# A graph network kernel: windows of 80 instead of 128 target nodes, accumulators cleared on ScalarE, and the steps at the ends of both layers in another order

## The chip, the cores and the metric

The kernel runs on 1 core of one Trainium2 chip. The metric is the device time of one execution in microseconds (us), as a median of several runs.

## What is computed

There are N = 6250 nodes with 128 features each and E = 106250 edges, sorted by their target node `dst`. Two layers follow one another, each closed by a residual and a layer norm. Cut to what matters:

```python
# layer 0
msg = concat([x[src], edge]) @ W_msg.T + b_msg
h   = segment_sum(msg, dst, N) / deg
x   = layernorm(x + relu(concat([x, h]) @ W_app.T + b_app))
# layer 1
h   = relu(concat([x[src], x[dst]]) @ W1 + b1)
w   = sigmoid(h @ W2 + b2)
agg = segment_sum(w * x[src], dst, N)
out = layernorm(x + layernorm(x + agg) * gamma + beta)
```

## The kernel before, in words

**Groups.** The edges are cut into G = 104 groups of 1024, each held as 8 tiles of 128 edges. Since the edges are sorted by target, one group touches a short run of nodes. `W` = 128 (line 43) is the width of the window of nodes that a group may touch, beginning at `base`, the smallest target of the group. The kernel counts at run time whether all groups fit in their windows, and takes the function `windowed` if so, the function `general`, which goes through every window, if not (line 1212). Four groups are in flight: `SLOTS` = 4 buffers of every kind, and a *turn* is four groups, so there are 26 turns.

**Layer 0, per group.** GpSimd (POOL) fetches the 1024 rows `x[src]` with 8 indirect DMAs (`gather_x`, line 205), and waits for `agg0` of the group four back before it overwrites the buffer. VectorE (DVE) builds 8 one-hot matrices `S`, 128 edges by W nodes in f32, by comparing an iota with `rel` = dst - base (line 663). TensorE (PE) multiplies the edge features and then the gathered rows, as stationary operands, by `S` as the moving one (line 696), and counts the edges of each node with a one-column stationary operand (line 567). VectorE adds the three windows from PSUM to `acc_x`, `acc_e` and `acc_deg` in SBUF (`sums`, line 562), where nodes lie along the free axis. So W is the number of moving columns of lines 696, 567 and 910, and the width of the one-hots of lines 663 and 862 and of the additions of line 562.

**Layer 0, per turn.** 242 nodes (a *pair* of blocks of BN = 121) are finished behind the groups: ScalarE (ACT) cuts them out of the accumulators (`act_cut0`), PE multiplies by the weights (`pe_x0`, `pe_products0`, `pe_mix0`), VectorE makes the layer norm (`dve_sum0`, `dve_norm0`), PE transposes the result (`pe_turn0`) and multiplies it by both halves of W1 (`pe_pq0`): P, which belongs to the source and goes with the new x into the DRAM tensor `table`, and Q, which belongs to the target and is split in three bf16 parts (`dve_parts0`) for the DRAM tensor `q_parts`. ScalarE issues both stores (`act_store0`, lines 497 and 499), and both count on the one semaphore `tab_out`.

**Layer 1, per group.** POOL waits for all of `tab_out` (`tables_stored`) and then gathers rows of `table` (line 805, 8 per group, again with four buffers, `agg1`). SP loads the row `rel_bc`, broadcast to all partitions, and the window of `q_parts` (lines 778 and 763). VectorE builds a transposed one-hot `ST` in bf16 in one instruction of 1024 elements per partition (line 834), whose partitions are the nodes of the window. PE adds the gathered P (line 897) and `ST` times the three parts of Q (line 899: `ST` is stationary, the window lies along the rows, the moving operand has 128 columns). VectorE makes the logits (line 580), ScalarE the sigmoid (line 586), VectorE the weighted one-hots (`weigh`, line 862), PE the weighted sum (line 910), VectorE the addition to `acc_x`. Pairs are finished in three VectorE phases, `dve_first1`, `dve_second1`, `dve_third1`, of which the second and third run one turn later.

**Order.** The order on each engine is written out by hand in `step`, and semaphores tie the engines. After the last turn the last two pairs (24 and 25) are finished, partly after the last group. The prologue is a block of its own, closed by a synchronisation of all engines and the branch; in it POOL already gathers the first `EARLY` = 2 groups, VectorE clears `acc_x` (line 252) and ScalarE copies the zeros to `acc_e` and `acc_deg` (lines 301, 302). Between the layers VectorE clears `acc_x` again (line 868).

Of the kernel before, what the change touches and what calls it, by code (L numbers as in the profile page):

```python
# [31 lines left out]
P = 128  # L32
# [8 lines left out]
EARLY = 2  # L41
PEELED = 3
W = 128
# [35 lines left out]
def build(nc, x, src, dst, edge, w_msg, b_msg, w_app, b_app, w1, b1, w2, b2, gamma, beta, out):  # L79
# [11 lines left out]
    with ctx:  # L91
# [29 lines left out]
        b2_col = sb("b2_col", [P, 1])  # L121
        dst_nat = sb("dst_nat", [G, GE], I32)
# [60 lines left out]
        ps_side = bank("ps_side")  # L183


        ld_dst, ld_par, memset_ok, iota_ok, acc_zero = (sem(n) for n in ("ld_dst", "ld_par", "memset_ok", "iota_ok", "acc_zero"))
# [8 lines left out]
        q_split, ln0, ln1, tab_out = (sem(n) for n in ("q_split", "ln0", "ln1", "tab_out"))  # L195
# [16 lines left out]
        with pro as block:  # L212
            @block.sync
            def _(sp):
# [17 lines left out]
                sp.wait_ge(rel_out, DMA)  # L232
# [14 lines left out]
            def _(dve):  # L247
                nc.vector.memset(dst_nat[:, :], N - 1).then_inc(memset_ok, 1)
# [3 lines left out]
                nc.vector.memset(acc_x[:, :], 0.0).then_inc(acc_zero, 1)  # L252
# [46 lines left out]
            def _(act):  # L299
                act.wait_ge(acc_zero, 1)  # L300
                nc.scalar.copy(acc_e[:, :], acc_x[:, :])
                nc.scalar.copy(acc_deg[:, :], acc_x[0:1, :])
# [98 lines left out]
        def pe_products0(pe, t):  # L401

            pe.wait_ge(cut, t + 1)
            if there(t - 1):
                pe.wait_ge(parts, t)
            hs = ps4[0][:, 0:PN]
            nc.tensor.matmul(hs, waT, n_x[:, :], start=True, stop=False)  # L407
            nc.tensor.matmul(hs, wbT, n_e[:, :], start=False, stop=False)
            nc.tensor.matmul(hs, b_msg_row, n_deg[:, :], start=False, stop=True).then_inc(prod, 1)  # L409

        def act_products0(act, t):
            act.wait_ge(prod, t + 1)
            nc.scalar.copy(turned[:, 0:PN], ps4[0][:, 0:PN]).then_inc(prod_cp, 1)
# [30 lines left out]
        def dve_norm0(dve, t):  # L444

            at = LN0_STEPS * t
            if there(t - 1):
                dve.wait_ge(tab_out, 2 * DMA * t)
# [15 lines left out]
        def pe_pq0(pe, t):  # L464
# [4 lines left out]
            for v in range(2):  # L469
                x1_v, cols = x1T[:, BN * v:BN * (v + 1)], slice(v * D, (v + 1) * D)  # L470
                nc.tensor.matmul(ps4[0][0:BN, cols], x1_v, w1_sb[:, D:2 * D], start=True, stop=True)
                nc.tensor.matmul(ps4[3][0:BN, cols], x1_v, w1_sb[:, 0:D], start=True, stop=False)
                last = nc.tensor.matmul(ps4[3][0:BN, cols], ones[0:1, 0:BN], b1_row, start=False, stop=True)  # L473
            last.then_inc(pq, 1)

        def dve_parts0(dve, t):
# [4 lines left out]
            if there(t - 1):  # L481
                dve.wait_ge(tab_out, 2 * DMA * t)
# [8 lines left out]
        def act_store0(act, t):  # L491
            act.wait_ge(pq, t + 1)
            if there(t - 1):
                act.wait_ge(tab_out, 2 * DMA * t)
# [4 lines left out]
            act.dma_start(pair_rows(q_parts, t), q_blk[:, :, :]).then_inc(tab_out, DMA)  # L499
# [71 lines left out]
        def tables_stored(eng):  # L571
            eng.wait_ge(tab_out, PAIRS * 2 * DMA)
# [16 lines left out]
        def windowed():  # L589
# [51 lines left out]
            def dve_layer0(dve):  # L641
# [51 lines left out]
            def pe_layer0(pe):  # L693
# [7 lines left out]
                def step(i, u):  # L701
                    g = SLOTS * i + u
                    if u == 0 and there(i - 2):
                        pe_pq0(pe, i - 2)
                    if u == 2 and there(i - 1):
                        pe_x0(pe, i - 1)
                        pe_products0(pe, i - 1)
# [5 lines left out]
                    counted(u, ps_agg[u % 2])  # L713
                    if u == 2 and there(i - 1):
# [13 lines left out]
                pe_pq0(pe, PAIRS - 2)  # L728
# [510 lines left out]
```

## Time and profile before

| what | value |
|---|---|
| median of 3 runs | 2180.88 us (2177.29 to 2185.48) |
| the profiled execution | 2181.52 us, its span 2179.9 us |
| POOL busy | 1600.4 us, 73% of the span |
| PE busy | 1561.1 us, 72% |
| VectorE busy | 1155.1 us, 53% |
| ScalarE busy | 119.3 us, 5% |
| mean granted TensorE clock | 0.82 of full speed |
| chain that ended last | POOL 46%, PE 20%, issue 19%, DMA 10% |

The chain of waits is followed back from the last instruction to what released it. "Issue" is time in which an engine waited for nothing that the profile shows. The span is measured from the first to the last instruction; 1.6 us of the execution lie outside it.

### The profile page before, as it was taken

The numbers are of one execution on the slowest core, as the hardware profiler recorded it, in microseconds if no ns is written. First come the engines' busy times: TensorE is split into PE (matmuls) and PEld (weight loads), VectorE is DVE, ScalarE is ACT, GpSimd is POOL, SyncE is SP. The second block draws the span as 40 slices with busy tenths as digits, with TensorE's granted clock in tenths as the row PEclk, the third lists the DMA queues.
The fourth block names the chain that finished last, engine by engine and source line by source line (L and its number), as shares of the span: only waits on it lengthen the run. The fifth ranks groups of instructions, "written<-read, shape, count | busy, mean of one in ns | idle before, by whom it ended". The sixth has DMA issues, their size and how long they took to land.

```text
span 2179.9 us, 39824 instructions
## 1 busy us (share of the span) xinstructions
PE 1561.1 (72%) x11036; PEld 1401.5 (64%) x11036; DVE 1155.1 (53%) x5823; ACT 119.3 (5%) x320; POOL 1600.4 (73%) x1672
## 2 busy tenths in 40 slices
PE   4666877887787788678747767667677677776764
PEld 3656766666666677567546666666666666666764
DVE  4344434434434434444345666576666666666666
ACT  2000000000000000000000000000000000000000
POOL 7777777777777777777377777777777777777772
PEclk9898688778778768886778888888888888888887
DMA  3443443434434434444255555555555555555551
GB/s 119 120 121 113 121 120 112 131 111 119 124 111 124 119 111 128 115 120 114 62 138 142 149 148 146 146 147 145 146 147 143 144 150 146 143 145 146 148 139 51
DMA packets 190044, 279.28 MB, mean 128 GB/s; under 512 B 78061, under 2 KB 123268, under 8 KB 190005
## 3 DMA queue, kind: packets, MB, share of 16 engines
q0 software_dynamic: 66560, 163.68, 27.4%
q1 hardware_dynamic: 103752, 100.66, 15.7%
q10 hardware_dynamic: 19693, 14.48, 2.3%
q8 instruction: 16, 0.26, 0.0%
q14 instruction: 23, 0.19, 0.0%
HBM read 263.98 MB, written 14.69 MB: 128 GB/s over the span
## 4 chain that ended last, share of the span: by engine, by line
POOL 46%; PE 20%; issue 19%; DMA 10%; DVE 1%; POOLq 0%; SPq 0%; ACT 0%; DVEq 0%; ACTq 0%
POOL ring L205 27%; POOL ring L805 19%; PE ps L897 7%; DMA ring<-table,src_slot 7%; PE ps_agg L696 5%; PE ps L899 4%; DMA ring<-in_x_dram,src_slot 2%; PE ps_agg L910 2%; DMA x_blk<-in_x_dram 1%; PE ps L392 0%; DVE S L862 0%; PE ps L393 0%; PE ps_agg L567 0%; PE ps L407 0%; PE ps L409 0%
## 5 line engine op out<-in xcount | busy, mean ns | idle before, releaser
L805 POOL DMA_INDIRECT ring<-table,src_slot x832 | 798.4, 960 | 285.9 <-issue 246.1
L205 POOL DMA_INDIRECT ring<-in_x_dram,src_slot x832 | 801.1, 963 | 257.8 <-issue 252.4
L897 PE MATMUL ps<-ring,ident 128*128 128x128 f32 x1664 | 484.3, 383 | 293.7 <-DMA ring<-table,src_slot 265.4
L696 PE MATMUL ps_agg<-S,ring 128*128 128x128 f32 x3328 | 521.5, 326 | 216.6 <-DMA ring<-in_x_dram,src_slot 210.9
L696 PEld LDWEIGHTS ps_agg<-S,ring 128*128 128x128 f32 x3328 | 490.3, 236 | 245.5 <-DMA ring<-in_x_dram,src_slot 223.1
L897 PEld LDWEIGHTS ps<-ring,ident 128*128 128x128 f32 x1664 | 345.3, 257 | 311.3 <-issue 222.3
L899 PE MATMUL ps<-q_win,ST 128*128 128x128 bf16 x2496 | 347.0, 261 | 0.0
L580 DVE SCALAR_TENSOR_TENSOR act_out<-ps,bcast 128x128 f32<-128x128 f32 x832 | 190.3, 286 | 254.3 <-PE ps L899 253.7
L899 PEld LDWEIGHTS ps<-q_win,ST 128*128 128x128 bf16 x2496 | 269.2, 122 | 28.9
L562 DVE TENSOR_TENSOR acc_x<-acc_x,ps_agg 128x128 f32 x208 | 60.0, 288 | 355.2 <-PE ps_agg L696 229.0
L862 DVE TENSOR_SCALAR S<-iota_w,rel,weight 128x128 f32<-128x128 f32 x832 | 223.4, 362 | 6.0 <-ACT weight L586 4.6
L910 PE MATMUL ps_agg<-S,ring 128*128 128x128 f32 x1664 | 209.7, 279 | 3.4 <-DVE S L862 3.4
L910 PEld LDWEIGHTS ps_agg<-S,ring 128*128 128x128 f32 x1664 | 195.2, 193 | 3.6 <-DVE S L862 3.6
L663 DVE TENSOR_SCALAR S<-iota_w,rel 128x128 f32<-128x128 f32 x832 | 177.2, 301 | 9.9
L429 DVE TENSOR_SCALAR deg_max<-ps 121x2 f32<-121x2 f32 x26 | 4.1, 159 | 186.2 <-PE ps L421 186.2
L586 ACT ACTIVATE weight<-logit,b_col 128x8 f32<-128x8 f32 x104 | 31.3, 301 | 973.8 <-DVE act_out L580 973.8
L483 DVE CAST q_blk<-ps 121x256 bf16<-121x256 f32 x26 | 11.0, 423 | 118.9 <-PE ps L473 118.9
L580 DVE DVE_READ_ACCUMULATOR act_out<-ps,bcast 128x1 f32 x832 | 68.6, 82 | 0.0
L567 PE MATMUL ps_agg<-S,onesb 128*1 128x128 bf16 x832 | 68.2, 227 | 0.0
L567 PEld LDWEIGHTS ps_agg<-S,onesb 128*1 128x1 bf16 x832 | 47.7, 85 | 14.3 <-issue 3.8
L834 DVE TENSOR_SCALAR ST<-rel_bc,iota_p 128x1024 bf16<-128x1024 bf16 x104 | 50.4, 485 | 0.0
L350 DVE SCALAR_TENSOR_TENSOR root<-newton,root 121x2 f32<-121x2 f32 x234 | 38.4, 164 | 8.1
(112 smaller groups left out, 1025.2 us busy)
## 6 DMA issues: line engine op xcount, KB each, us to landing
ring<-in_edge_attr_dram SPq DMA_DIRECT2D x103, 512.0 KB, 3.5
rel_bc<-rel_rows SPq DMA_DIRECT2D x104, 256.0 KB, 3.5
ring<-in_x_dram,src_slot POOLq DMA_INDIRECT x832
ring<-table,src_slot POOLq DMA_INDIRECT x832
q_win<-q_parts SPq DMA_DIRECT2D x104, 96.0 KB, 2.1
table<-tab_blk ACTq DMA_DIRECT2D x26, 242.0 KB
q_parts<-q_blk ACTq DMA_DIRECT2D x26, 181.5 KB
src_slot<-in_src_dram SPq DMA_DIRECT2D x206, 4.0 KB, 1.7
```

What stands on the lines that cost most here:

```text
L205: nc.gpsimd.indirect_dma_start(out=ring[:, u, j * D:(j + 1) * D], out_offset=None, in_=x, in_offset=bass.IndirectOffsetOnAxis(ap=src_slot[ ...
L562: return nc.vector.tensor_tensor(into[:, bass.ds(at, W)], into[:, bass.ds(at, W)], psum_cols, ALU.add)
L567: last = nc.tensor.matmul(psum[0:1, 2 * W:3 * W], onesb[:, 0:1], S_top[:, u, j, 1:2 * W:2], start=j == 0, stop=j == TILES - 1)
L580: last = nc.vector.scalar_tensor_tensor(act_out[:, j, :], cols, 0.0, w2_bc, ALU.max, ALU.mult, accum_out=logit[:, u, j:j + 1])
L663: last = nc.vector.tensor_scalar(S[:, u, j, :], iota_w[:, :], rel[:, bass.ds(TILES * g + j, 1)], None, ALU.is_equal)
L696: last = nc.tensor.matmul(ps_agg[u % 2][:, at:at + W], ring[:, u, lhs_at + j * D:lhs_at + (j + 1) * D], S[:, u, j, :], start=j == 0, stop= ...
L805: nc.gpsimd.indirect_dma_start(out=ring[:, u, 2 * j * D:2 * (j + 1) * D], out_offset=None, in_=table, in_offset=bass.IndirectOffsetOnAxis( ...
L834: nc.vector.tensor_scalar(ST[:, u, :, :].rearrange("w j p -> w (j p)"), rel_bc[:, u, :], iota_p[:, 0:1], None, ALU.is_equal).then_inc(st_r ...
L862: last = nc.vector.tensor_scalar(S[:, u, j, :], iota_w[:, :], rel[:, bass.ds(TILES * g + j, 1)], weight[:, u, j:j + 1], ALU.is_equal, ALU. ...
L897: nc.tensor.matmul(cols, ident[:, :], ring[:, u, (2 * j + 1) * D:(2 * j + 2) * D], start=True, stop=False)
L899: last = nc.tensor.matmul(cols, ST[:, u, j, :], q_win[:, u, k * D:(k + 1) * D], start=False, stop=k == 2)
L910: last = nc.tensor.matmul(ps_agg[u % 2][:, 0:W], ring[:, u, 2 * j * D:(2 * j + 1) * D], S[:, u, j, :], start=j == 0, stop=j == TILES - 1)
```

## The change

It sets W to 80 and EARLY to 3. A small tile `zero` (128x128) is set by VectorE, and ScalarE fills all three accumulators from it, broadcast. In layer 0 ScalarE clears the 242 columns of `acc_x` of a pair right after cutting them (`clear`), and the clearing between the layers goes. The products of a pair get a PSUM bank of their own (`ps_hs`) and begin when the first of three cuts is done. P is multiplied before Q and has its own semaphore `pq_p`; the stores of `table` and `q_parts` are counted apart (`tab_out`, `q_out`), and POOL waits for `table` alone at the start of layer 1. At the ends of the layers steps change places. `q_win`, `rel_bc` and `ST` use 80 partitions. SP's wait for `rel_rows` moves from the prologue to the start of layer 1.

```diff
-EARLY = 2
+EARLY = 3
-W = 128
+W = 80
+        ps_hs = bank("ps_hs")
...
                 sp.dma_start(rel_rows, rel_nat[:, :]).then_inc(rel_out, DMA)
-                sp.wait_ge(rel_out, DMA)
...
+                nc.vector.memset(zero[:, :], 0.0).then_inc(zero_ok, 1)
-                nc.vector.memset(acc_x[:, :], 0.0).then_inc(acc_zero, 1)
...
-                nc.scalar.copy(acc_e[:, :], acc_x[:, :])
-                nc.scalar.copy(acc_deg[:, :], acc_x[0:1, :])
+                for acc, n in ((acc_x, D), (acc_e, D), (acc_deg, 1)):
+                    nc.scalar.copy(acc[0:n, :].rearrange("p (k w) -> p k w", w=W),
+                                   zero[0:n, 0:W].unsqueeze(1).to_broadcast([n, WINDOWS, W]))
...
@@ act_cut0 @@
-                last = nc.scalar.copy(to[0:n, :], of[0:n, bass.ds(PN * t, PN)])
-            last.then_inc(cut, 1)
+                nc.scalar.copy(to[0:n, :], of[0:n, bass.ds(PN * t, PN)]).then_inc(cut, 1)
@@ pe_products0 @@
-            pe.wait_ge(cut, t + 1)
+            pe.wait_ge(cut, 3 * t + 1)
             if there(t - 1):
-                pe.wait_ge(parts, t)
-            hs = ps4[0][:, 0:PN]
+                pe.wait_ge(prod_cp, t)
+            hs = ps_hs[:, 0:PN]
             nc.tensor.matmul(hs, waT, n_x[:, :], start=True, stop=False)
+            pe.wait_ge(cut, 3 * t + 2)
             nc.tensor.matmul(hs, wbT, n_e[:, :], start=False, stop=False)
+            pe.wait_ge(cut, 3 * t + 3)
@@ pe_pq0 @@
             for v in range(2):
-                nc.tensor.matmul(ps4[0][0:BN, cols], x1_v, w1_sb[:, D:2 * D], start=True, stop=True)
                 nc.tensor.matmul(ps4[3][0:BN, cols], x1_v, w1_sb[:, 0:D], start=True, stop=False)
                 last = nc.tensor.matmul(ps4[3][0:BN, cols], ones[0:1, 0:BN], b1_row, start=False, stop=True)
+            last.then_inc(pq_p, 1)
+            if there(t - 1):
+                pe.wait_ge(parts, t)
+            for v in range(2):
+                last = nc.tensor.matmul(ps4[0][0:BN, cols], x1_v, w1_sb[:, D:2 * D], start=True, stop=True)
             last.then_inc(pq, 1)
...
@@ VectorE, end of layer 0 @@
+                dve_parts0(dve, PAIRS - 2)
                 sums(TURNS - 1, SLOTS - 1)
-                dve_parts0(dve, PAIRS - 2)
...
@@ TensorE, last turn of layer 0; edges(i, u): the edge and counting part of a group @@
+                    if u == 2 and last_turn:
+                        edges(i, 3)
+                    if is_last(i, u):
+                        pe_turn0(pe, PAIRS - 2)
+                        pe_x0(pe, PAIRS - 1, final=True)
+                        pe_pq0(pe, PAIRS - 2)
                     pe.wait_ge(gath0[u], TILES * DMA * (i + 1))
                     summed(u, 0, 0).then_inc(agg0, 1)
-                    if u == 3 and there(i - 1):
+                    if u == 3 and there(i - 1) and not is_last(i, u):
                         pe_turn0(pe, i - 1)
...
-                pe_pq0(pe, PAIRS - 2)
-                pe_x0(pe, PAIRS - 1, final=True)
...
@@ ScalarE, layer 0 @@
+                def clear(t):
+                    wait_apart(act, cut, 3 * (t + 1))
+                    nc.scalar.copy(acc_x[:, bass.ds(PN * t, PN)].rearrange("p (v c) -> p v c", v=2),
+                                   zero[:, 0:BN].unsqueeze(1).to_broadcast([P, 2, BN])).then_inc(cleared, 1)
                         act_cut0(act, i - 1)
+                        clear(i - 1)
                         act_products0(act, i - 1)
...
                 act_x0(act, PAIRS - 1)
+                act_store0(act, PAIRS - 2)
                 act.wait_ge(acc0, G)
                 act_cut0(act, PAIRS - 1)
-                act_store0(act, PAIRS - 2)
...
@@ SP, layer 1 @@
+                sp.wait_ge(rel_out, DMA)
                 for u in range(SLOTS):
                     load(0, u)
-                tables_stored(sp)
+                parts_stored(sp)
...
@@ VectorE, layer 1 @@
-                dve.wait_ge(cut, PAIRS)
-                nc.vector.memset(acc_x[:, :], 0.0).then_inc(cleared, 1)
-                dve.wait_ge(cleared, 1)
+                dve.wait_ge(cleared, PAIRS)
...
-                dve_second1(dve, PAIRS - 2)
                 dve_logits(dve, SLOTS - 1, G - 1, 2)
                 sums(TURNS - 1, SLOTS - 2)
                 weigh(TURNS - 1, SLOTS - 1)
+                dve_second1(dve, PAIRS - 2)
+                sums(TURNS - 1, SLOTS - 1)
                 dve_third1(dve, PAIRS - 2)
-                sums(TURNS - 1, SLOTS - 1)
+                dve.wait_ge(ln1, LN1_STEPS * (PAIRS - 1))
...
@@ TensorE, layer 1 @@
-                            last = nc.tensor.matmul(cols, ST[:, u, j, :], q_win[:, u, k * D:(k + 1) * D],
+                            last = nc.tensor.matmul(cols, ST[0:W, u, j, :], q_win[0:W, u, k * D:(k + 1) * D],
...
@@ ScalarE, end of layer 1 @@
-                act_store1(act, PAIRS - 2)
                 act.wait_ge(acc1, G)
                 act_cut1(act, PAIRS - 1)
+                act_store1(act, PAIRS - 2)
```

## Rows read from the trace of the kernel before

**Rows 1.** Busy time by stage: layer 0 and layer 1.

```profile
core 0: us, PE busy (x) PEld busy (x) DVE busy (x) ACT busy (x) POOL busy (x), PEclk, DMA share, GB/s
31.00:1060.70 1029.70, 787.65 (x5038) 685.32 (x5039) 430.47 (x1940) 60.08 (x173) 777.66 (x816) 0.81 0.41 117
...
1093.40:2145.00 1051.60, 737.71 (x5800) 687.42 (x5800) 671.79 (x3678) 41.69 (x128) 798.40 (x832) 0.83 0.52 145
```

**Rows 2.** Waits of POOL: for whom, us in total, times, longest.

```profile
POOL ring L805 <- DMA q_parts<-q_blk: 32.8, 1, 32.8
POOL ring L805 <- PE ps_agg L910: 7.0, 23, 0.3
```

**Rows 3.** Timeline of layer 0: a gather beside the one-hots (start, length, idle before).

```profile
1006.79 1.66 DVE L663 TENSOR_SCALAR S<-iota_w,rel 128x128 f32<-128x128 f32 x8
...
1008.19 1.06 POOL L205 DMA_INDIRECT ring<-in_x_dram,src_slot  x1 [0.30 <-issue]
```

**Rows 4.** Timeline of layer 1: weighted one-hots, and a gather beside the bf16 one-hot.

```profile
1114.05 2.14 DVE L862 TENSOR_SCALAR S<-iota_w,rel,weight 128x128 f32<-128x128 f32 x8 [1.71 <-ACT weight L586]
...
1116.02 1.37 POOL L805 DMA_INDIRECT ring<-table,src_slot  x1 [0.30 <-issue]
1116.10 0.48 DVE L834 TENSOR_SCALAR ST<-rel_bc,iota_p 128x1024 bf16<-128x1024 bf16 x1
```

**Rows 5.** Timeline of PE, end of layer 0: 4 instructions of one moving column, 16 of 128.

```profile
1059.97 0.58 PE L418 MATMUL ps<-ones,n_deg 1*121 1x1 f32 x4
...
1065.23 2.05 PE L696 MATMUL ps_agg<-S,ring 128*128 128x128 f32 x16
```

**Rows 6.** Timeline of the prologue and the start of layer 0.

```profile
2.62 7.21 POOL L205 DMA_INDIRECT ring<-in_x_dram,src_slot  x1 [0.86 <-DMA src_slot<-in_src_dram]
...
29.21 0.35 SPq L231 DMA_DIRECT2D rel_rows<-rel_nat  x1
...
34.59 1.02 POOL L205 DMA_INDIRECT ring<-in_x_dram,src_slot  x1 [3.99 <-issue]
...
43.43 0.29 DVE L562 TENSOR_TENSOR acc_x<-acc_x,ps_agg 128x128 f32 x1 [3.79 <-PE ps_agg L696]
```

**Rows 7.** Waits of SP's queue: the one at the prologue's end.

```profile
SPq L212 <- DMA rel_rows<-rel_nat: 2.6, 1, 2.6
```

**Rows 8.** The chain that ended last, at the change of layers (start, length).

```profile
1067.28 0.43 PE ps L455 x2
...
1072.80 1.11 PE ps L407 x2
...
1088.58 0.43 DVE q_blk L483
...
1090.28 2.91 DMA q_parts<-q_blk
```

**Rows 9.** Timeline of the end of layer 1.

```profile
2149.41 0.17 DVE L338 TENSOR_SCALAR var<-moments 121x2 f32<-121x2 f32 x1
...
2152.22 2.00 PE L910 MATMUL ps_agg<-S,ring 128*128 128x128 f32 x16
...
2153.30 0.26 DVE L580 SCALAR_TENSOR_TENSOR act_out<-ps,bcast 128x128 f32<-128x128 f32 x1
...
2155.41 2.14 DVE L862 TENSOR_SCALAR S<-iota_w,rel,weight 128x128 f32<-128x128 f32 x8 [0.17 <-ACT weight L586]
...
2159.91 0.60 DVE L356 TENSOR_SCALAR fin<-z,moments,root 121x128 f32<-121x128 f32 x2
...
2161.10 0.29 DVE L562 TENSOR_TENSOR acc_x<-acc_x,ps_agg 128x128 f32 x1 [0.60 <-PE ps_agg L910]
...
2162.39 0.42 DVE L525 TENSOR_TENSOR z<-ps_side,x_blk 121x256 f32<-121x256 f32 x1 [1.00 <-PE ps_side L517]
```

**Rows 10.** Timeline at the start of layer 1: gathers beside the clearing of acc_x.

```profile
1091.92 5.39 DVE L868 MEMSET acc_x<- 128x6400 f32 x1 [1.28 <-issue]
...
1094.70 0.95 POOL L805 DMA_INDIRECT ring<-table,src_slot  x1 [0.30 <-issue]
```

More of the change, by code:

```diff
@@ L194, in build @@
         x1_tr, x1_cp, pq, p_cp, parts = (sem(n) for n in ("x1_tr", "x1_cp", "pq", "p_cp", "parts"))
-        q_split, ln0, ln1, tab_out = (sem(n) for n in ("q_split", "ln0", "ln1", "tab_out"))
+        q_split, ln0, ln1, tab_out, q_out, pq_p = (sem(n) for n in ("q_split", "ln0", "ln1", "tab_out", "q_out", "pq_p"))
         cleared = sem("cleared")
@@ L412, in act_products0 @@
             act.wait_ge(prod, t + 1)
-            nc.scalar.copy(turned[:, 0:PN], ps4[0][:, 0:PN]).then_inc(prod_cp, 1)
+            nc.scalar.copy(turned[:, 0:PN], ps_hs[:, 0:PN]).then_inc(prod_cp, 1)
         def pe_mix0(pe, t):
@@ L498, in act_store0 @@
             act.wait_ge(parts, t + 1)
-            act.dma_start(pair_rows(q_parts, t), q_blk[:, :, :]).then_inc(tab_out, DMA)
+            act.dma_start(pair_rows(q_parts, t), q_blk[:, :, :]).then_inc(q_out, DMA)
         def sp_x1_pair(sp, t):
@@ L699, in summed, with edges @@
                     return last
-                def step(i, u):
+                def edges(i, u):
                     g = SLOTS * i + u
[L703 to L707, printed above, removed]
                     pe.wait_ge(edge_in[u], DMA * (i + 1 + is_last(i, u)))
@@ L713, in step @@
                     counted(u, ps_agg[u % 2])
+                def step(i, u):
+                    last_turn = isinstance(i, int) and i == TURNS - 1
+                    if u == 0 and there(i - 2):
+                        pe_pq0(pe, i - 2)
+                    if u == 2 and there(i - 1):
+                        pe_x0(pe, i - 1)
+                        pe_products0(pe, i - 1)
+                    if not is_last(i, u):
+                        edges(i, u)
                     if u == 2 and there(i - 1):
                         pe_mix0(pe, i - 1)
+                    if u == 2 and last_turn:
[4 more added lines that the diff above has]
+                        pe_pq0(pe, PAIRS - 2)
                     pe.wait_ge(gath0[u], TILES * DMA * (i + 1))
                     summed(u, 0, 0).then_inc(agg0, 1)
-                    if u == 3 and there(i - 1):
+                    if u == 3 and there(i - 1) and not is_last(i, u):
                         pe_turn0(pe, i - 1)
@@ L750, in act_layer0 @@
                 act_x0(act, PAIRS - 1)
+                act_store0(act, PAIRS - 2)
                 act.wait_ge(acc0, G)
                 act_cut0(act, PAIRS - 1)
-                act_store0(act, PAIRS - 2)
-                for phase in (act_products0, act_turn0, act_store0):
+                act_products0(act, PAIRS - 1)
+                clear(PAIRS - 1)
+                for phase in (act_turn0, act_store0):
                     phase(act, PAIRS - 1)
@@ L762, in load_window @@
                         sp.wait_ge(h_done, 2 * (g - SLOTS + 1))
-                    sp.dma_start(q_win[:, u, :], q_parts[bass.ds(at, W), :]).then_inc(q_in[u], DMA)
+                    sp.dma_start(q_win[0:W, u, :], q_parts[bass.ds(at, W), :]).then_inc(q_in[u], DMA)
                 def load(i, u, last=False):
```

25 lines of the change are left out of this document (15 added, 10 removed).

## The prediction, on record before the changed kernel was seen

> **What bounds the kernel now.** I read the busy time by stage first. Each layer is one long stage, and only POOL works through it without a gap: layer 0 has 816 gathers behind the prologue, layer 1 has 832 [rows 1]. One gather takes 0.95 us and the next starts 0.30 us later, also where nothing is late [rows 10], so the pace is 1.25 us. 816 x 1.25 + 832 x 1.25 = 2060 us of the 2180. Then the waits of POOL: in layer 1 it waits for TensorE in 23 places, never over 0.3 us, which is no more than the gap that it has anyway [rows 2]. The reader is to see that PE, busy 787.65 of 1029.70 us in layer 0, and VectorE, 430.47, are followers [rows 1]; a faster follower gives nothing by itself. What is left beside the pace is small: gathers stretched by other work, 777.66 - 816 x 0.945 = 6.5 us in layer 0 and 798.40 - 832 x 0.945 = 12.2 us in layer 1 [rows 1]; one wait of 32.8 us between the layers, the longest POOL has [rows 2]; some 34 us ahead of the second run of gathers and 35 us behind the last one.
>
> **The narrower window on PE and VectorE.** In layer 0, 16 instructions of 128 moving columns take 2.05 us, 0.13 each; 4 instructions of one moving column take 0.58, 0.145 each [rows 5]. The time is that of loading 121 or 128 stationary columns, so 80 moving columns instead of 128 give lines 696 and 910 next to nothing. Line 899 keeps its 128 stationary and moving columns. On VectorE a one-hot takes 1.66/8 = 0.21 us [rows 3] and a weighted one 2.14/8 = 0.27 [rows 4]; 48 elements fewer at about 1 ns an element take off 0.05. That is 1664 x 0.05 = 83 us of VectorE's time, all beside POOL's gathers. What it can give POOL lies in the stretched gathers only. In layer 0 I let the 6.5 us shrink as the one-hots do, by a quarter: -1.6 (bounds: -6.5, all of it gone, and +4). In layer 1 two kinds stretch: one-hots a little, as 1.06 instead of 0.95 [rows 3], and the bf16 `ST`, after whose start at 1116.10 the gather beside it took 1.37, 0.43 more [rows 4]. `ST` keeps its 1024 elements per partition and so its 0.48 us. I give half of the 12.2 to the one-hots, a fifth of that goes: -1.2 (bounds: -12.2, and the second rival).
>
> Here a rule of the Trainium skill speaks another way. The gather of rows 4 waited almost to the end of the `ST` beside it, while in layer 0 all stretching together, 6.5 us, is a small part of 832 x 0.21 = 175 us of one-hots. The page "SBUF — State Buffer" (Who interferes with whom) states that a VectorE instruction in a two-port mode, which an SBUF `tensor_scalar` can enter, locks a port pair shared with GpSimd for its whole length, and the other fully blocks. By that rule, if each one-hot stood in a gather's way, the sum would gain the whole 83 us; the row of `ST` agrees with the lock, the stage total of layer 0 says that one-hots rarely meet it.
>
> **Prologue.** POOL's last early gather ended at 30.60 and its next began at 34.59, 3.99 later [rows 6]. The last to arrive at the block's end was SP, which waited 2.6 us for `rel_rows` [rows 7], from about 29.6, where the issue of that store ended [rows 6], to 32.2. Now that wait is gone, and a third group keeps POOL busy 10.0 us longer, to 40.6; POOL itself is then last. From the last arrival to POOL's next gather passed 34.59 - 32.2 = 2.4 us. So the gap falls from 3.99 to 2.4: -1.6 (bounds: 0 and -2.5). What is late next: VectorE and PE start 8.4 us later with POOL, and POOL may not begin group 4 before group 0 is summed. That was so by 43.43, 8.8 us behind POOL's new start at 34.59 [rows 6], so now by 43.0 + 8.8 = 51.8; POOL asks at 43.0 + 10.0 = 53.0. It is covered by 1.2 us; without the cover the loss is what is missing. VectorE loses a clearing of about 5.4 us, and ScalarE makes three copies of 6320 columns instead of two; all end before the loads that the prologue waits for, at no cost.
>
> **Change of layers.** POOL's wait of 32.8 us is a chain of pair 24, group 103 and pair 25. Before, pair 24's transpose stood at 1067.28 with group 103 already summed, and pair 25's products began at 1072.80, 5.5 later [rows 8]. The new order on PE is: transpose (0.43), x of pair 25 with its copies and products (about 2.6, done before as well), P and Q of pair 24 (2.1), and only then the gathered part of group 103 (2.0), because the transpose is now queued ahead of it and waits for VectorE's norm. Behind it come VectorE's additions and ScalarE's first cut, 0.3 + 0.6 + 0.4, formerly out of the way. Products begin at about 1075.6: +2.8. Starting at the first of three cuts instead of the third is in that. On the other side, POOL now waits for `table` alone: P comes first, its last third of the six multiplications (1.3 us) is no longer ahead, and VectorE's splitting from 1088.58 to 1090.28 [rows 8] is off the chain while ScalarE's copy of 0.4 stays: -1.3 - 1.7 + 0.4 = -2.6. The store's landing I take as 2.9, as that of `q_parts` [rows 8], since `table`'s is not shown; it has a third more bytes. Sum +0.2 (bounds: -2.5, if PE runs these steps at full clock and lands sooner, and +3, if the store of `table` is slower by the bytes and the queue). The clearing of 5.39 us [rows 10] lay beside gathers of 0.95 and was awaited by nobody until the first rows had come: 0. `clear` on ScalarE, with the products' copy queued behind it and PE's mix waiting for that, takes 0.4 while PE multiplies for over 1 us: 0.
>
> **Tail.** Before, VectorE ran the second phase of pair 24 from 2149.41 to 2153.30, 3.9 us, ahead of the last logits, whose inputs were complete at about 2152.2. Then came the last sigmoid, one-hots from 2155.41 to 2157.55, PE to 2161.0 and, beside PE, the third phase of pair 24, to 2160.51; additions at 2161.10, pair 25 at 2162.39 [rows 9]; PE's end I take from the idle time before the additions. After: logits from 2152.4 to 2153.3; the sum of group 102 needs PE's 2.00 us from 2152.22 and so starts at 2154.3; one-hots 2154.5 to 2156.25, 0.4 shorter. Then the second phase, 3.9, to 2160.2, beside PE, which is done by 2159.7; the additions 2160.5 to 2160.8; the third phase, 3.0, to 2163.85, now ahead of pair 25, whose transposes are ready at 2161.9. Pair 25 starts at 2163.9 instead of 2162.4: +1.5 (bounds: -1 and +3). From there nothing changes.
>
> **Sum.** -1.6 - 1.2 - 1.6 + 0.2 + 1.5 = -2.7 us. The sum stands on the profiled execution, 2181.5 us (span 2179.9 and 1.6 outside it): 2178.8. That execution is 0.6 above the median, so 2178.2; I say 2178.5. A measurement of this kernel can tell about 0.5% from no change, that is 11 us: "no change".
>
> **The rivals.**
> First rival, *a fast prologue*: the first gather took 7.21 us, from 2.62 to 9.83 [rows 6], while VectorE cleared `acc_x`; if the clearing caused it, it shrinks to about 0.95 and POOL, now last in the prologue, gains 6.3: 2172. Against it, the same clearing of 5.39 us beside gathers of 0.95 [rows 10]. Chance 0.08.
> Second rival, the slower side, *`ST` in step with the gathers*: groups come every 10 us on POOL, and VectorE's steps follow them, so shorter one-hots move all 104 `ST` to another point of a gather. Each that falls where the one of rows 4 fell costs 0.43. All would cost 104 x 0.43 = 45 less the share they have now, at most 12.2: over 2210. It is slower by more than 11 us from 26 additional hits; 2192 to 2213. For it, the mechanism is in the trace; against it, the mean gather of layer 1, 798.40/832 = 0.960, says few hit now, and the paths ahead of `ST` vary. Chance 0.06.
> Third rival, *the ends cost more*: +3 at the layers and +3 at the tail, with a lost cover in the prologue: 2184 to 2187. Chance 0.08.
> Fourth rival, *fewer collisions and better ends together*: -12.2 - 6.5 stretched, -2.5, -2.5: about 2160, or part of it to 2169. Chance 0.05.
> Fifth rival, *each one-hot holds back a gather for its whole length*: then POOL gains the 83 us that VectorE saves, 2181.5 - 83 = 2098. Against it stand the 6.5 us of stretching beside 175 us of one-hots. Chance 0.01. This is what the lock on the page named above would make of them.
> That the windows do not fit and `general` runs: the widest group of these inputs spans 66 nodes, 80 are there; no chance.
>
> **How the numbers follow.** Forecast 0.72. Faster by over 0.5% are the fourth and fifth rival: 0.06; slower the second: 0.06; the rest 0.88. The range takes the first and third rival in: 2170 to 2188, which leaves out 0.12 and some of the measurement's spread (2177 to 2185 before).
>
> **What would show it.** Right: POOL at 1.25 us a gather with no gap inside a layer; one-hots about 0.16 and 0.22 each; line 696 at its old length; POOL's gap at the block's end near 2.4; its wait between the layers 31 to 34 us; pair 25's line 525 about 19 us behind the last gather's end. Wrong: a gather of 1.37 in most groups, a wait of POOL for group 0, or line 696 shorter by a third together with a shorter layer.

## The result, and the profile after

The changed kernel takes 2350.76 us, a median of 4 runs (2343.27 to 2351.62); the kernel before takes 2183.18 beside it (4 runs). The ratio is 1.0762 [1.0739, 1.0786]: slower by 7.6%, where "no change" was forecast.

The page of the changed kernel: busy time, the slices of PE and POOL, the chain that ended last by engine, and five groups.

```profile
PE 2214.9 (94%) x11036; PEld 2023.0 (86%) x11036; DVE 1080.6 (46%) x5822; ACT 134.3 (6%) x347; POOL 1581.4 (67%) x1672
...
PE   3999999999999999999959999999999999999995
...
POOL 6776666666667666666247777777777777767761
...
PE 93%; DVE 1%; ACT 1%; DMA 1%; issue 1%; POOL 1%; SPq 0%; DVEq 0%; ACTq 0%
...
L707 PE MATMUL ps_agg<-S,ring 128*128 128x80 f32 x3328 | 746.6, 423 | 8.2 <-DVE S L674 8.2
...
L927 PE MATMUL ps<-ring,ident 128*128 128x128 f32 x1664 | 612.0, 472 | 17.0 <-DMA ring<-table,src_slot 17.0
...
L940 PE MATMUL ps_agg<-S,ring 128*128 128x80 f32 x1664 | 379.4, 423 | 2.3 <-DVE S L893 2.3
...
L893 DVE TENSOR_SCALAR S<-iota_w,rel,weight 128x80 f32<-128x80 f32 x832 | 203.8, 336 | 7.8 <-ACT weight L597 1.7
L674 DVE TENSOR_SCALAR S<-iota_w,rel 128x80 f32<-128x80 f32 x832 | 154.9, 277 | 9.9
```

PE was a follower, 72% busy; now it is busy for 94% of the span and is 93% of the chain. It runs the same 11036 instructions and is 2214.9 - 1561.1 = 653.8 us longer at it. Lines 707 and 940 are the lines 696 and 910 of before. Line 927, the 897 of before, was not narrowed, and went from 383 to 472 ns: so it isn't the narrow operand alone that is slow, it is the whole engine. VectorE got its 75 us (1155.1 to 1080.6), with nobody to use them.

Busy time by stage, inside layer 0 and inside layer 1 (the columns of [rows 1]):

```profile
500.00:1141.00 641.00, 626.82 (x2871) 553.74 (x2871) 226.88 (x1125) 40.16 (x114) 436.96 (x464) 1.00 0.39 108
1202.00:2290.00 1088.00, 1048.79 (x5694) 993.08 (x5694) 634.32 (x3614) 41.11 (x126) 785.87 (x824) 1.00 0.44 126
```

And the waits of POOL, as in [rows 2]:

```profile
POOL ring L207 <- PE ps_agg L707: 92.0, 22, 4.4
POOL ring L836 <- DMA table<-tab_blk: 60.6, 1, 60.6
POOL ring L836 <- PE ps_agg L940: 39.4, 22, 2.2
```

POOL now waits for PE 22 times in layer 0, once a turn and up to 4.4 us each, and 22 times for up to 2.2 us in layer 1; and its wait between the layers went from 32.8 [rows 2] to 60.6.

The timeline of one turn of layer 0 of the changed kernel, PE and one gather:

```profile
602.17 3.54 PE L707 MATMUL ps_agg<-S,ring 128*128 128x80 f32 x16
...
606.26 7.12 PE L707 MATMUL ps_agg<-S,ring 128*128 128x80 f32 x32
...
613.92 3.70 PE L707 MATMUL ps_agg<-S,ring 128*128 128x80 f32 x16
...
634.83 0.94 POOL L207 DMA_INDIRECT ring<-in_x_dram,src_slot  x1 [4.40 <-PE ps_agg L707]
...
646.47 3.54 PE L707 MATMUL ps_agg<-S,ring 128*128 128x80 f32 x16
```

And the timeline of PE in the same place of the kernel before:

```profile
599.83 2.05 PE L696 MATMUL ps_agg<-S,ring 128*128 128x128 f32 x16 [3.42 <-DMA ring<-in_x_dram,src_slot]
...
619.80 3.78 PE L696 MATMUL ps_agg<-S,ring 128*128 128x128 f32 x16 [5.58 <-DMA ring<-in_x_dram,src_slot]
...
628.20 3.78 PE L696 MATMUL ps_agg<-S,ring 128*128 128x128 f32 x16
...
632.64 3.84 PE L696 MATMUL ps_agg<-S,ring 128*128 128x128 f32 x32
```

The kernel before shows two lengths of the same work. Behind a wait of 5.58 us for gathered rows, 16 instructions take 3.78 us; by 632.64 it is 3.84 for 32, half as much each. These are the two levels of the granted clock, 1.2 and 2.4 GHz. In the changed kernel only the longer length stands, also over a turn of 44 us in which PE never waits for rows and never stands still for more than 0.53 us. One turn of PE is 646.47 - 602.17 = 44.3 us, and POOL's four groups are 32 x 1.25 = 40.0. The slower of the two sets the pace.

The clock column reads 1.00 over all of this, which the lengths contradict. The start of the kernel before, where 16 instructions take 3.75 us, reads 1.00 too: in these traces the column says something only from the first recorded change of level on. I go by lengths where none is recorded.

The time went into four places. The best partner for this is the kernel with the changed order and 128 columns (first experiment, span 2179.7 us). Layer 0's last gather ended at 1141.87 instead of 1055.05: +86.8. POOL's wait between the layers is 60.6 instead of 37.6: +23.0. Layer 1's gathers take 1097.3 instead of 1050.9: +46.4. From the last gather's end to the end of the span pass 49.3 instead of 36.1: +13.2. Together 169.4, the whole difference of the spans.

### The profile page after: what moved, and what is told of

Its sections match the earlier page's. It is cut to its first block, busy times and chain, and to the rows that moved or that the text cites. A ratio compares the mean times of both kernels' runs of the same rounds, so it can differ in the third digit from the quotient of the medians.

```text
span 2349.1 us, 39965 instructions
## 1 busy us (share of the span) xinstructions
PE 2214.9 (94%) x11036; PEld 2023.0 (86%) x11036; DVE 1080.6 (46%) x5822; ACT 134.3 (6%) x347; POOL 1581.4 (67%) x1672
## 4 chain that ended last, share of the span: by engine, by line
PE 93%; DVE 1%; ACT 1%; DMA 1%; issue 1%; POOL 1%; SPq 0%; DVEq 0%; ACTq 0%
PE ps_agg L707 30%; PE ps L927 19%; PE ps_agg L940 15%; PE ps L929 11%; PE ps_agg L575 3%; PE ps L393 2%; PE ps L474 2%; PE ps L394 2%; PE ps L475 2%; PE ps L424 1%; PE ps_hs L408 1%; PE ps_hs L412 1%; PE ps L481 1%; PE ps L421 1%; PE ps_hs L410 1%
## 5 line engine op out<-in xcount | busy, mean ns | idle before, releaser
L707 PE MATMUL ps_agg<-S,ring 128*128 128x80 f32 x3328 | 746.6, 423 | 8.2 <-DVE S L674 8.2
L707 PEld LDWEIGHTS ps_agg<-S,ring 128*128 128x128 f32 x3328 | 723.9, 332 | 34.3 <-issue 23.4
L927 PE MATMUL ps<-ring,ident 128*128 128x128 f32 x1664 | 612.0, 472 | 17.0 <-DMA ring<-table,src_slot 17.0
L927 PEld LDWEIGHTS ps<-ring,ident 128*128 128x128 f32 x1664 | 457.2, 335 | 17.5 <-issue 14.6
L929 PE MATMUL ps<-q_win,ST 80*128 80x128 bf16 x2496 | 438.9, 314 | 0.0
L929 PEld LDWEIGHTS ps<-q_win,ST 80*128 80x128 bf16 x2496 | 340.0, 151 | 51.9
L940 PE MATMUL ps_agg<-S,ring 128*128 128x80 f32 x1664 | 379.4, 423 | 2.3 <-DVE S L893 2.3
L940 PEld LDWEIGHTS ps_agg<-S,ring 128*128 128x128 f32 x1664 | 367.8, 333 | 2.5 <-DVE S L893 2.5
L570 DVE TENSOR_TENSOR acc_x<-acc_x,ps_agg 128x80 f32 x208 | 49.7, 239 | 514.5 <-PE ps_agg L940 252.9
L893 DVE TENSOR_SCALAR S<-iota_w,rel,weight 128x80 f32<-128x80 f32 x832 | 203.8, 336 | 7.8 <-ACT weight L597 1.7
L674 DVE TENSOR_SCALAR S<-iota_w,rel 128x80 f32<-128x80 f32 x832 | 154.9, 277 | 9.9
L575 PE MATMUL ps_agg<-S,onesb 128*1 128x80 bf16 x832 | 71.9, 261 | 0.0
```

The lines of the kernel that those rows point to most:

```text
L575: last = nc.tensor.matmul(psum[0:1, 2 * W:3 * W], onesb[:, 0:1], S_top[:, u, j, 1:2 * W:2], start=j == 0, stop=j == TILES - 1)
L674: last = nc.vector.tensor_scalar(S[:, u, j, :], iota_w[:, :], rel[:, bass.ds(TILES * g + j, 1)], None, ALU.is_equal)
L707: last = nc.tensor.matmul(ps_agg[u % 2][:, at:at + W], ring[:, u, lhs_at + j * D:lhs_at + (j + 1) * D], S[:, u, j, :], start=j == 0, stop= ...
L893: last = nc.vector.tensor_scalar(S[:, u, j, :], iota_w[:, :], rel[:, bass.ds(TILES * g + j, 1)], weight[:, u, j:j + 1], ALU.is_equal, ALU. ...
L927: nc.tensor.matmul(cols, ident[:, :], ring[:, u, (2 * j + 1) * D:(2 * j + 2) * D], start=True, stop=False)
L929: last = nc.tensor.matmul(cols, ST[0:W, u, j, :], q_win[0:W, u, k * D:(k + 1) * D], start=False, stop=k == 2)
```

## Experiments

The theory after the result: *with 80 moving columns PE's clock doesn't come back to the upper level behind a wait, and at the lower level PE, not POOL, is the pace.* Rivals: the new order or the clearing on ScalarE; the 80 instead of 128 rows of `ST` and `q_win`; the narrower tiles of VectorE and PSUM. Ratios are to the kernel before, run beside it.

**All of the change but the width.**

```diff
-W = 80
+W = 128
```

> The changed kernel with windows of 128 again; clearing, order and EARLY as changed. Theory A (80 moving columns keep TensorE at the lower clock level, and TensorE becomes the bound): TensorE's 16 instructions of the weighted sum take 1.9 us in most groups again, POOL's pace is 1.25 us a gather without gaps, 2165 to 2183 us. The fast prologue (first gather 1.1 instead of 7.2 us) stays and gives some 6 us. Rival B (the new order at the layers' ends or the clearing on ScalarE costs the 170 us): about 2350 us again.

Measured: 2178.99 us (10 runs), ratio 0.9972 [0.9961, 0.9983]. Order, clearing and `EARLY` cost nothing of the 7.6%.

**The kernel before with the width alone** (80 rows of `q_win`, `rel_bc` and `ST` with it).

```diff
-W = 128
+W = 80
```

> The kernel before with windows of 80 and nothing else. Theory A: 2340 to 2360 us, line 696 at 0.22 us an instruction nearly throughout (3.5 us for 16), TensorE over 90% busy. Rival B: 2175 to 2185 us.

Measured: 2343.79 us (4 runs), ratio 1.0735 [1.0714, 1.0756]. PE is busy for 94%. The width alone brings 7.4% of the 7.6%.

**80 columns for VectorE, 128 for PE.** The tile `S` is 128 wide, its columns 80 to 127 are set to zero once, and PE multiplies by all 128; one-hots, additions and rows of `ST` stay at 80. The result is the same.

```diff
-        S = sb("S", [P, SLOTS, TILES, W])
+        S = sb("S", [P, SLOTS, TILES, P])
...
+                for u in range(SLOTS):
+                    nc.vector.memset(S[:, u, :, W:P], 0.0)
...
-                        last = nc.tensor.matmul(ps_agg[u % 2][:, at:at + W],
-                                                ring[:, u, lhs_at + j * D:lhs_at + (j + 1) * D], S[:, u, j, :],
+                        last = nc.tensor.matmul(ps_agg[u % 2][:, at:at + 128],
+                                                ring[:, u, lhs_at + j * D:lhs_at + (j + 1) * D], S[:, u, j, 0:128],
```

> The changed kernel, windows of 80 for VectorE, the loads, ST and q_win, but TensorE multiplies by 128 moving columns of S, of which 48 are zeros set once. Theory A: the 170 us are gone, 2160 to 2180 us, both clock levels seen again. Rival C (what counts is something else of the 80: 80 rows of ST and q_win in line 929, VectorE's shorter instructions moving the waits, or smaller loads): still above 2300 us.

Measured: 2174.49 us (7 runs), 0.9951 [0.9936, 0.9967]. The loss is gone although PE does 60% more columns in these lines (the counting, line 567 of before, has 128 too). POOL's wait at the change of layers:

```profile
POOL ring L838 <- DMA table<-tab_blk: 35.9, 1, 35.9
```

**80 rows of `ST` and `q_win`, 128 columns of everything else.**

```diff
+W = 128
+R = 80
...
-                            last = nc.tensor.matmul(cols, ST[0:W, u, j, :], q_win[0:W, u, k * D:(k + 1) * D],
+                            last = nc.tensor.matmul(cols, ST[0:R, u, j, :], q_win[0:R, u, k * D:(k + 1) * D],
```

> The changed kernel with W = 128, only the rows of ST, q_win and rel_bc are 80. Theory A: no effect of the rows, 2165 to 2183 us as with windows of 128. Rival C (the 80 rows lower the clock): layer 0 as before, layer 1 longer by up to 80 us.

Measured: 2179.92 us (10 runs), 0.9982 [0.9972, 0.9991]. The rows alone cost no time. They do cost clock in layer 1, where `ST` is used: the same stretch with 128 rows (first experiment) and with 80:

```profile
1240.00:2100.00 860.00, 608.01 (x4786) 566.73 (x4785) 564.43 (x3100) 33.82 (x106) 652.59 (x681) 0.84 0.52 146
```

```profile
1240.00:2100.00 860.00, 657.77 (x4798) 619.40 (x4798) 563.35 (x3110) 33.84 (x106) 652.33 (x682) 0.76 0.46 133
```

PE is busy for 50 us more at 0.76 instead of 0.84, and POOL hides it. The third experiment, with 80 rows too, also has 0.76 there. So in layer 1 fewer rows and fewer columns both lower the level, and no run has 80 moving columns beside 128 rows: how much of layer 1's loss the columns would bring by themselves is not shown. Layer 0 has no `ST`; there the columns alone decide.

**Widths between**, each the changed kernel with one number changed.

```diff
-W = 80
+W = 112
```

> The changed kernel with windows of 112. Theory A (the number of moving columns decides): between the times at 80 (2350) and 128 (2179 us); as the effect at 80 is complete, I expect 112 nearer to 128: 2170 to 2200 us, both levels seen. If it depended on the rows or on 80 as such, 2350 would not be approached either, so this run tells the course and not a rival.

> The changed kernel with windows of 96. Theory A: no worse than 2350 us; if the level rises again here, below 2200; a course with a step between two sizes is expected rather than a line (a line from 80 to 128 would give 2293 here and 2236 at 112).

> The changed kernel with windows of 88. At 80 TensorE never rises in either layer, at 96 it does in both. If the step lies between 80 and 88: 2170 to 2180 us; between 88 and 96: 2340 to 2352 us; if one layer rises and the other not: 2220 to 2290.

Measured: 112: 2178.42 us (8 runs), 0.9970 [0.9953, 0.9986]. 96: 2172.08 (5), 0.9971 [0.9953, 0.9989]. 88: 2213.80 (2), 1.0146 [1.0117, 1.0176]. No price per column fits these times: from 128 to 96 nothing is lost, at 88 something (a little less than the 2220 us at which the expectation began), at 80 all. The clock falls in smaller steps: from 400 to 1040 us, in layer 0, it is 0.80 with 128 columns (first experiment), 0.76 with 112, 0.72 with 96 and 0.55 with 88. The time shows it only when PE falls behind POOL. At 88 the page shows where; the rows are PE's busy share, POOL's, and the granted clock.

```profile
PE   3999999999999999999947777766777677767774
...
POOL 6776777777767777777247777777777777777772
PEclk9999956555558565555557888888888888888886
```

In layer 0 PE is full and the clock mostly at its lower level, 0.55 on average from 400 to 1070 us (the first five slices stand before the first recorded change: 16 instructions take 3.72 us there). In layer 1 it is at 0.83 and PE waits for the gathers again. So each layer has its own width at which PE falls behind. Layer 0's gathers end at 1069.5 instead of 1052.1 with 96 columns, and POOL waits 62.0 instead of 35.7 us between the layers: 17.4 + 26.3 = 43.7 us; the medians are 41.7 apart.

**128 columns in layer 0 only**, as in the third experiment, against which the lines are shown; line 940 of layer 1 stays at 80, and reads them from the same wide tile `S`.

```diff
-                        last = nc.tensor.matmul(ps_agg[u % 2][:, 0:128], ring[:, u, 2 * j * D:(2 * j + 1) * D],
-                                                S[:, u, j, 0:128], start=j == 0, stop=j == TILES - 1)
+                        last = nc.tensor.matmul(ps_agg[u % 2][:, 0:80], ring[:, u, 2 * j * D:(2 * j + 1) * D],
+                                                S[:, u, j, 0:80], start=j == 0, stop=j == TILES - 1)
```

> Windows of 80, TensorE multiplies by 128 moving columns (48 of zeros) in layer 0 only; the weighted sum of layer 1 keeps 80. Theory A: layer 0 runs at the pace of POOL (33 groups' gathers in 1030 us), layer 1 stays at the lower level and takes 1085 to 1095 us behind a shorter change of layers: 2215 to 2235 us. Rival E (layer 1 was only slow because layer 0 left the level low): 2170 us.

Measured: 2225.83 us (2 runs), 1.0204 [1.0173, 1.0236]. The granted clock over the 40 slices, and two stretches of layer 1:

```profile
PEclk9888788788697687978555555555555555555555
```

```profile
1120.00:1140.00 20.00, 20.00 (x112) 19.00 (x112) 8.65 (x51) 0.34 (x2) 15.13 (x17) 0.50 0.46 135
1200.00:2170.00 970.00, 946.57 (x5137) 896.50 (x5135) 583.21 (x3314) 36.43 (x114) 696.50 (x731) 0.50 0.43 126
```

This is the theory in one picture. Layer 0 runs at POOL's pace, its gathers end at 1049.93 (1048.99 in the third experiment). From 1068 us, at the change of layers, the level is 0.50 and stays there to the end, so layer 1 was not slow only because layer 0 left the level low, and it is the columns that PE reads and not the width of the tile in memory. In 1120 to 1140 PE worked for 20.00 of 20 us and wasn't lifted. The page "TensorE: Matmul & The Clock Gate" of the Trainium skill (What's actually happening) says that "the default state is throttled, and activity releases the throttle"; the traces agree on the default (16 instructions take 3.75 us at the start of the kernel before), and these rows show that a PE busy by the profile's measure need not be released.

**Only the edge and counting part of layer 0 at 128 columns**; the gathered part and layer 1 at 80 (again shown against the third experiment).

```diff
-                        last = nc.tensor.matmul(ps_agg[u % 2][:, at:at + 128],
-                                                ring[:, u, lhs_at + j * D:lhs_at + (j + 1) * D], S[:, u, j, 0:128],
+                        last = nc.tensor.matmul(ps_agg[u % 2][:, at:at + (P if at else W)],
+                                                ring[:, u, lhs_at + j * D:lhs_at + (j + 1) * D], S[:, u, j, 0:P if at else W],
```

> Windows of 80; in layer 0 only the edge part and the counting have 128 moving columns, half of the matrix work; the gathered part has 80, and the weighted sum of layer 1 too. If one wide run of 16 instructions in each group is enough for the level to rise, layer 0's gathers end at 1050 to 1060 us and the whole takes 2220 to 2235 us; if not, 1130 to 1145 and 2330 to 2352.

Measured: 2228.79 us (2 runs), 1.0215 [1.0179, 1.0251]; layer 0's gathers end at 1049.32. Its clock by slices:

```profile
PEclk9767778677677777767555555555555555555555
```

Wide operands in half of the large sums are enough to bring the level back in layer 0.

**Extra work to lift the clock, the 80 columns kept.** In every turn, or in the first turn only, 24 products of zeros with 256 bf16 columns go ahead of the first group's edges, into a part of the bank that nobody reads.

```diff
+                def burst():
+                    for _ in range(24):
+                        nc.tensor.matmul(ps_agg[0][:, 256:512], identb[:, :], zero.bitcast(BF16)[:, :], start=True, stop=True)
...
+                    if u == 0:
+                        burst()
```

> The changed kernel; in layer 0, once a turn, TensorE multiplies 24 times 256 columns of zeros in bf16 ahead of the edges of a group (extra work whose result nobody reads; 5 us at the lower level, 2.6 at the upper). Theory A: the level rises in the burst and falls back behind it, as 80 columns do not hold it, so layer 0 gains little or loses by the added work: its gathers end between 1080 and 1230 us (1142 without), layer 1 as before. Rival D (two stable states: TensorE, once above, stays there, since then it is done in time): layer 0 at POOL's pace, gathers end at 1050 to 1060 us.

> As the run with bursts each turn, but with a single burst, ahead of group 0. Theory A: the level rises in it and falls back at the first wait of TensorE, and with 80 columns never rises again: gathers of layer 0 end between 1130 and 1145 us, 2345 to 2355 us in all. Rival D (the upper level keeps itself, once reached): gathers of layer 0 end at 1050 us as with bursts each turn.

Every turn: 2220.84 us (1 run). Layer 0's gathers end at 1050.08, at POOL's pace, with 80 columns and more work on PE. That is where the rival in the expectation had them (a level that keeps itself, once reached), and not the 1080 to 1230 of the theory; the single burst tells the two apart. Its timeline behind one burst:

```profile
623.70 1.91 PE L707 MATMUL ps_agg<-S,ring 128*128 128x80 f32 x16
...
625.92 3.80 PE L707 MATMUL ps_agg<-S,ring 128*128 128x80 f32 x32
...
641.03 3.70 PE L707 MATMUL ps_agg<-S,ring 128*128 128x80 f32 x16
...
647.18 6.95 PE L707 MATMUL ps_agg<-S,ring 128*128 128x80 f32 x32
```

The same 16 instructions take 1.91 us behind the burst and 3.70 behind the next wait for rows, until the next burst. Once only: 2336.45 us (1 run), layer 0's gathers end at 1130.10: the theory's range (1130 to 1145), and not the rival's 1050. PE's timeline there, and the clock by slices:

```profile
44.21 1.91 PE L707 MATMUL ps_agg<-S,ring 128*128 128x80 f32 x16
...
62.87 3.80 PE L707 MATMUL ps_agg<-S,ring 128*128 128x80 f32 x32
...
70.51 3.70 PE L707 MATMUL ps_agg<-S,ring 128*128 128x80 f32 x16 [3.46 <-DMA ring<-in_x_dram,src_slot]
```

```profile
PEclk9655555555555555555555555555555555555555
```

80 columns held the upper level for over 20 us of unbroken work; the first wait for rows, 3.46 us, ended it, and for the 1010 us from 130 to 1140 the mean is 0.50. So in layer 0 narrow work keeps the level but didn't regain it. That is the trap: POOL bounds this kernel, so PE must wait, and each wait asks the clock to come back. In layer 1 it isn't quite never. The run with one burst came up once, at 1278.6 us, and fell again 13.7 us later, when PE had caught up and waited 4.56 us for rows:

```profile
1270.31 3.65 PE L946 MATMUL ps_agg<-S,ring 128*128 128x80 f32 x16
...
1280.45 1.96 PE L946 MATMUL ps_agg<-S,ring 128*128 128x80 f32 x16
```

With bursts in every turn of layer 0, layer 1 came up three times, for 6.8 to 17.1 us. What set these few rises off is open.

**The small terms.** The kernel before with `EARLY` = 3 alone, and with `EARLY` = 3 and the prologue's clearing on ScalarE from the small tile:

> The kernel before with EARLY = 3 alone. First gather 7.2 us as before; POOL reaches the end of the prologue at 40.6; gather 25 starts 4.1 us later, at 44.7, as the gap behind the block does not shrink when POOL comes last: no change, within 1 us. By the prediction's step the gap would be 2.4 and 1.6 us would be won.

> The kernel before with W = 128, EARLY = 3 and the first clearing on ScalarE from a small tile. If the long memset on VectorE held POOL's first gather: that gather takes 1.1 instead of 7.2 us and gather 25 starts at 38 instead of 44.6 us; 6 us off, 2173 to 2179 us beside 2182. If the faster first gather came from anything else of the change, 2181 to 2184.

Measured: 2181.67 us (10 runs), 0.9997 [0.9988, 1.0006]; and 2172.30 (4 runs), 0.9960 [0.9944, 0.9975]. The first gather of each, in this order:

```profile
2.62 7.21 POOL L205 DMA_INDIRECT ring<-in_x_dram,src_slot  x1 [0.86 <-DMA src_slot<-in_src_dram]
...
44.23 1.01 POOL L205 DMA_INDIRECT ring<-in_x_dram,src_slot  x1 [4.15 <-issue]
```

```profile
2.62 1.11 POOL L206 DMA_INDIRECT ring<-in_x_dram,src_slot  x1 [0.85 <-DMA src_slot<-in_src_dram]
...
38.17 1.01 POOL L206 DMA_INDIRECT ring<-in_x_dram,src_slot  x1 [4.12 <-issue]
```

Without VectorE's clearing of 5.39 us the first gather takes 1.11 instead of 7.21, and the first gather of the next block begins 6.1 us earlier. The two profiled spans differ by 10.8 us; of the rest, 2 us lie in less stretched gathers of layer 0 and 3 behind the last gather, which varies by that much. But the clearing beside it is not all that the long gather needs. The second experiment (the kernel before with W = 80) has the same clearing in the same place, and its first gather is fast:

```profile
2.62 1.11 POOL L205 DMA_INDIRECT ring<-in_x_dram,src_slot  x1 [0.90 <-DMA src_slot<-in_src_dram]
3.36 5.33 DVE L252 MEMSET acc_x<- 128x6320 f32 x1 [1.26 <-issue]
```

What tells these two starts apart is open.

**The third experiment with the ends in the old order**: both ends, and layer 0's alone. The lines are TensorE's at layer 0's end; VectorE's and ScalarE's steps went back with them.

```diff
-                    if is_last(i, u):
-                        pe_turn0(pe, PAIRS - 2)
-                        pe_x0(pe, PAIRS - 1, final=True)
-                        pe_pq0(pe, PAIRS - 2)
...
+                pe_pq0(pe, PAIRS - 2)
+                pe_x0(pe, PAIRS - 1, final=True)
```

> Windows of 80 with 128 moving columns (48 of zeros), and at both ends of the layers the order of before (only the edge part of the last group stays early). POOL's wait between the layers falls from 36 to 30 or 31 us, the end behind the last gather by 0 to 1 us: 2165 to 2172 us, the fastest of all. If the new order at the ends cost nothing: 2172 to 2176.

> As the run with both ends in the old order, but the end of layer 1 in the order of the change. If the old order there cost what its trace suggests (pair 25 began 19.3 us behind the last gather's end, 17.8 with the new order), this is 1 to 2 us faster, 2165 to 2168, with POOL's wait between the layers at 29 us. If that difference was chance (the level that TensorE has in the last group), the same time as there, 2167 to 2169.

Both ends: 2167.60 us (6 runs), 0.9934 [0.9922, 0.9946]. Layer 0's alone: 2165.30 (6 runs), 0.9925 [0.9908, 0.9942]. POOL's wait between the layers, of each:

```profile
POOL ring L836 <- DMA table<-tab_blk: 28.8, 1, 28.8
```

```profile
POOL ring L836 <- DMA table<-tab_blk: 29.6, 1, 29.6
```

Against 35.9 in the third experiment that is 6 to 7 us less in these traces; by the ratios the gain is 0.2 to 0.3%, with intervals that overlap the third experiment's. The last has the lowest median of all and beats both given kernels: 0.75% below the one before, 7.9% below the changed one. It keeps the clearing on ScalarE, the third early group, 80 columns for VectorE, 80 rows of `ST`, and gives PE 128 columns.

## Why the prediction was wrong

**The step that failed** is the reading of PE in "The narrower window on PE and VectorE": that PE is a follower and that its instructions keep their lengths, so that 80 columns give "next to nothing". At one level that holds: 16 instructions take 3.54 to 3.70 us with 80 columns and 3.58 to 3.78 with 128 at the lower one, 1.91 to 2.01 and 1.95 to 2.05 at the upper. But the 787.65 us of PE and the clock of 0.81 in [rows 1] were a mixture of both levels, and the mixture is not a property of the work but of what brings the clock back behind each wait. I took it as given. At the lower level alone PE's turn is 44.3 us against POOL's 40.0. Both lengths stood in the trace of before (3.78 and 3.84/2 for 16), and the sum of a turn at the longer one would have shown that PE follows only thanks to the upper level. None of the five rivals had it; the slower one was put on `ST`.

**The slower rival** went the other way. Gathers stretched to 1.35 us or more in layer 1 are 12 in the kernel before, 11 with the new order, 2 with 80 rows of `ST`, none with all at 80 but PE (third experiment).

**Stretched gathers**, -1.6 and -1.2 predicted. Over 0.945 us a gather, the 808 of layer 0 have 7.6 us with 128 columns (first experiment) and 1.2 with VectorE at 80 (third); the 832 of layer 1 have 11.6 and 7.5. So -6.4 and -4.1: right mechanism, too small, and far from the 83 us of the fifth rival. The one-hots came out at 1.46/8 = 0.18 and 1.94/8 = 0.24 us, not 0.16 and 0.22: an element less saved about half of what was taken for it.

**Prologue**, -1.6 predicted. *A fast prologue* was a rival at 0.08, and its 6 us came. The changed kernel:

```profile
2.85 1.11 POOL L207 DMA_INDIRECT ring<-in_x_dram,src_slot  x1 [1.13 <-DMA src_slot<-in_src_dram]
...
38.43 0.96 POOL L207 DMA_INDIRECT ring<-in_x_dram,src_slot  x1 [4.17 <-issue]
```

Before, this gather would have begun at 34.59 + 10.0 = 44.6 [rows 6]: -6.2. What I held against it, gathers of 0.95 beside the same clearing [rows 10], was evidence about later gathers, not about the first. Its condition, that the clearing causes the long gather, holds in part: with 128 columns the gather is long with it and short without it, with 80 it is short beside it too (second experiment). The term that I did count missed: the gap at the block's end stayed at 4.2 us and did not fall to 2.4. It is 4.15 with SP's wait (`EARLY` = 3 alone) and 4.05 without it (first experiment), so with POOL last it isn't SP's. The 2.4 was counted from SP's arrival, and could not be carried over to POOL's own.

**Change of layers**, +0.2 predicted. At 128 columns the wait is 37.6 against 32.8, +4.8, and the kernels with the old order show 28.8 to 30.5. The bound was +3. The sum took the queued steps of PE at the lengths of the upper level (2.0 us for the gathered part), and the level in that stretch is not fixed. The run with 128 columns in layer 0 only has the new order too, and up to there the code of the third experiment; it waits 29.6, the third 35.9. Over the same 19 us about the last gathers the third has 0.51, the other 0.91:

```profile
1034.00:1053.00 19.00, 18.55 (x76) 15.45 (x76) 2.69 (x11) 2.08 (x6) 11.34 (x13) 0.51 0.17 48
```

```profile
1034.00:1053.00 19.00, 15.93 (x108) 13.43 (x108) 6.20 (x31) 2.82 (x8) 12.27 (x13) 0.91 0.32 85
```

So about 6 us go with the level there, as much as the order seemed to cost, and what the order itself costs stays open. In the changed kernel the wait is 60.6. With bursts in every turn, where PE is in step with POOL but at the lower level over the whole change, it is 39.7; the other 21 us go with the work that PE was behind with.

**Tail**, +1.5 predicted. Pair 25's line 533 (the 525 of before) stands 18.3 us behind the last gather's end with the new order at 128 columns, 17.4 before [rows 9]: +0.9. But with one and the same new order it is also 17.8 (third experiment) and 19.4 (the last one), and with the old 19.3 (both ends back) and 20.1 (`EARLY` = 3 alone): the order of the tail can't be told from this scatter and stays open.

What stays open of the main cause: which property of the narrower operands the chip counts, and in layer 1 the share of the 80 rows. The runs show which widths recovered in which layer, not why.

## What to carry to other kernels

Before PE is called a follower, add up its work between two waits with the lengths of the lower level, and compare that with the bound: if it doesn't fit, the kernel lives on the upper level, and whatever thins PE's work may take it away. Narrowing an operand is then best done for the engine that profits (VectorE) and not for PE. And a change of one number is to be tried apart from the reordering around it, for here all the other parts together gave -0.3%, and the one number, alone, +7.4%. And a change that costs no time may still have cost clock: the 80 rows of `ST` and the 96 columns did, out of sight behind POOL.

## What the runs showed of the hardware

- 80 moving columns of f32 held the upper level for over 20 us. They didn't regain it in layer 0, and in layer 1 (with 80 rows of `ST`) only in four stretches of 6.8 to 17.1 us in two runs; 88 regained it in layer 1 and mostly not in layer 0; 96, 112 and 128 did in both, in layer 0 to a mean of 0.72, 0.76 and 0.80 of full speed.
- Stationary operands of 80 instead of 128 rows lowered the granted clock of layer 1 from 0.84 to 0.76 at 128 moving columns.
- A granted clock of 1.00 over a whole run doesn't mean 2.4 GHz: with 1.00 in the column, 16 instructions took 3.54 us, against 1.91 at the upper level. Two runs of the kernel before with W = 80 have a mean of 0.778 and 2343.29 us, the other two have 0.995 and 1.0, and 2344.29 and 2345.76 us.
- The first indirect DMA of the kernel took 7.21 us beside a VectorE clearing of 128x6400 (5.39 us), 1.11 without it, and 1.11 beside one of 128x6320 (5.33 us); later ones took 0.95 beside the clearing of 5.39. A gather that began at 28.03 us in the changed kernel, beside VectorE's `TENSOR_SCALAR` of 104x1024 elements from f32 to bf16 (27.72 us, 2.51 long), took 2.49.
